# An eight-core decoder layer on Trainium2: last quad in pieces, cross residual on TensorE, split norms, and a new order of steps

## The chip, the cores and the metric

One Trainium2 chip, all 8 cores, each with the same program on two of the sixteen samples. The metric is the device time in microseconds of the slowest core. Each time below is one execution of the whole program, weights loaded from HBM included.

## What is computed

For each sample of 128 rows and 256 columns: a self attention (16 heads of 16, causal), a cross attention to a context of 128 rows (16 heads of 16, with biases), and two layers of a local block (8 heads of 64, with normalised and rotated queries and keys, causal, and a gated MLP of 682 hidden columns with GELU). Cut to what matters:

```python
x = x + self_attention(layernorm(x))
x = x + cross_attention(layernorm(x), ctx)
y = layernorm(x)
for l in range(2):
    h = shift_token(y)                       # second half of the columns moves down one row
    q, k, v = heads(h @ wqkv[l])
    q, k = l2norm(q) * qs[l], l2norm(k) * ks[l]
    q, k = rotary_xpos(q, k)
    y = y + softmax(8 * q @ k.T, causal) @ v @ wo[l]
    h = layernorm(shift_token(y)) * g[l] + b[l]
    a, c = split(h @ w1[l] + b1[l])
    y = y + (a * gelu(c)) @ w2[l] + b2[l]
return x + y
```

All matmuls are float32; only the causal mask is added in bfloat16.

## The kernel before

Rows lie on the 128 partitions. Each core has two samples, 0 and 1, that are worked on in turns so that one fills the waits of the other. Each sample has four banks of PSUM, `B[0]` to `B[3]`, which are pairs: `pair[0]` is banks 0 and 2, `pair[1]` banks 1 and 3.

Every engine's stream comes from one list, `ORDER`, written out by hand or by a search outside this file. A line such as `0: attend 1, read shares 1` names the sample and then steps with their phase (0 self, 1 cross, 2 and 3 the local layers). `follow` walks the list once for each engine, and each engine emits those steps that it has a function for. So `ORDER` is the order of issue on each engine, and semaphores with counted values do the rest: an engine that waits holds up all that stands behind it in its own stream.

**Self and cross attention (phases SELF and CROSS).** `transpose rows` turns the normalised rows on TensorE (L575), `read rows` copies them to SBUF on ScalarE (L1016). Queries and keys are projected transposed (L582), values by rows (L589). `self keys` (L869) and `context keys` (L878) spread the keys so that one operand serves two heads. `mask` adds the causal mask into the banks (L637). `scores` (L672) makes 16 heads as four quads, quad j in bank j. `maximum` (L893, VectorE) takes a negated row maximum for each head, `exponentials` (L1054, ScalarE) are four operations for each quad with the row sum accumulated, `row sums` (L906) their reciprocals for each quad, `spread shares` (L1126, GpSimd) writes them out for each column, `transposes` (L696) turns the probabilities back into the same bank, and `read transposes` (L912, VectorE) copies 512 columns to `pT`. `transpose shares` (L705) and `read shares` (L1071) bring the reciprocals to the layout of the output. `attend` (L717) then makes both halves of the output into bank 1, `read outputs` (L919) multiplies 256 columns by the shares, `output projection` (L744) projects them, and `add` (L938) adds the residual on VectorE: `X` for self, `XB` (`X` with the output bias, L1144, GpSimd) for cross. Then `statistics` (L835 to L840, VectorE), `deviations` (L1115, GpSimd, a power of -0.5) and `normalise` (L862).

**Local layers (phases 2 and 3).** Two groups of four heads. `project heads` (L752) puts queries and keys of a group into one bank of 512 columns, `squares` (L1075, ScalarE) and `sums` (L943, L946, VectorE) give the squared norms, `norms` (L1169, GpSimd) the power of -0.5 for 8 columns, queries and keys together. `rotate` (L953, L959) multiplies by a cosine table (one operation of 512 columns) and a sine table with halves swapped (two of 256), `add heads` (L964) adds both for queries and keys, `normalise keys` (L971) scales the keys, and `transpose heads` (L767) and `read heads` (L1083) turn them. The queries' norms go into the exponent as its scale. `project values`, `local values` (L1079), `mask` (L647), `scores` (L684), `maximum` (L896, L900), `attend` (L728) and the rest follow for each group. `rotary factors` (L1162, L1164, GpSimd) multiplies the tables by the scales, once.

**MLP.** `shift` (L773), `statistics`, `normalise`, `transpose hidden` (L778), `hidden rows` (L979), six tiles of `first layer` (L792), `gates` (L1092, ScalarE), `gated` (L988, VectorE), `second layer` (L801), `last sum` (L994).

**Loads.** SP issues all loads in one stream, in the order of use. Before the last rows of each layer's `w_2` it waits for `pad` (L1137, GpSimd, clears the rest of the tile) of both layers; the loads of layer 1 stand behind that wait.

```python
                sp.wait_ge(padded, DEPTH)
                sp.dma_start(w_2[l][0:REST, FT - 1, :], a["w_2"][l, FULL:HID, :]).then_inc(ld_w2[l], 16)
```

## Time and profile before

| | us |
|---|---|
| median of 3 runs | 149.39 |
| lowest and highest | 148.55, 150.16 |
| the profiled execution | 148.38 |
| its span on the slowest core | 146.8 |
| spans of all cores | 145.9 to 146.8 |

The span runs from the first to the last instruction of a core; what lies around it (1.6 us here) is start and end of the program. The granted clock of TensorE was 1.00 of full speed on seven cores and 0.998 on the one profiled. In the profile, a line number is that of the kernel, PE is TensorE's matmuls, PEld its weight loads, DVE VectorE, ACT ScalarE, POOL GpSimd, SPq the queue of SP. Matmuls overlap their neighbours: the sum of their mean durations is above the busy time.

### The profile page before, as it was taken

How to read it: one execution, taken by the hardware profiler on the slowest of the kernel's cores; microseconds unless marked ns; L12 is line 12 of the kernel's file. 1: busy time of each engine (PE TensorE's matmuls, PEld its weight loads, DVE VectorE, ACT ScalarE, POOL GpSimd, SP SyncE). 2: the span in 40 equal slices, each digit the busy share in tenths (PEclk: the TensorE clock that was granted, in tenths of full speed). 3: DMA queues.
4: the chain of work that ended last, by engine and by line, in shares of the span. 5: the costliest groups of instructions: out<-in, count | busy, mean ns of one | idle time of the engine just before them, and what ended most of it. 6: DMA issues, size and time to landing. Idle time of an engine off the chain costs nothing.

```text
span 146.8 us, 3455 instructions; the slowest of 8 cores (145.9 to 146.8 us)
## 1 busy us (share of the span) xinstructions
PE 131.4 (89%) x980; PEld 102.5 (70%) x980; DVE 93.1 (63%) x248; ACT 77.4 (53%) x291; POOL 38.7 (26%) x77
## 2 busy tenths in 40 slices
PE   5998889999687699699998899999999998899992
PEld 4575756866475487484775798999685676699991
DVE  0333678796888659978855555339769864655332
ACT  3112899723948821458787422332488978521430
POOL 6110012120157304606602030007305702450000
PEclk9999999999999999999999999999999999999999
DMA  3798899999994000000000000000000000000002
GB/s 68 154 316 225 231 297 225 294 290 369 339 307 154 4 0 0 4 0 0 0 4 0 2 0 0 4 0 0 2 4 0 0 2 0 4 0 0 0 4 71
DMA packets 6721, 12.40 MB, mean 84 GB/s; under 512 B 1756, under 2 KB 5552, under 8 KB 6192
## 3 DMA queue, kind: packets, MB, share of 16 engines
q1 hardware_dynamic: 6272, 12.06, 27.2%
q10 hardware_dynamic: 432, 0.13, 0.5%
q8 instruction: 9, 0.15, 0.4%
q14 instruction: 8, 0.07, 0.2%
HBM read 11.92 MB, written 0.26 MB: 83 GB/s over the span
## 4 chain that ended last, share of the span: by engine, by line
PE 59%; ACT 12%; DVE 10%; issue 9%; DMA 4%; POOL 3%; SPq 1%; DVEq 1%; ACTq 0%; POOLq 0%
PE pair L792 13%; PE pair L752 10%; ACT probs L1054 9%; PE pair L801 7%; PE pair L744 5%; DMA X<-in_x 4%; PE pair L696 3%; PE pair L717 3%; PE pair L684 3%; PE pair L728 2%; PE pair L672 2%; PE pair L582 2%; PE pair L705 2%; PE pair L767 2%; POOL rn L1169 2%
## 5 line engine op out<-in xcount | busy, mean ns | idle before, releaser
L1054 ACT ACTIVATE probs<-pair,negmax 128x128 f32<-128x128 f32 x64 | 22.6, 395 | 6.2 <-DVE negmax L893 6.2
L752 PE MATMUL pair<-w_qkv,xL 128*128 128x256 f32 (+1 forms) x80 | 23.0, 426 | 0.1
L792 PEld LDWEIGHTS pair<-hT,w 128*128 128x128 f32 (+1 forms) x176 | 21.9, 190 | 0.7
L792 PE MATMUL pair<-hT,w 128*128 128x128 f32 (+1 forms) x176 | 22.4, 275 | 0.0
L1169 POOL TENSOR_TENSOR rn<-ss,minus_half 128x8 f32<-128x8 f32 x8 | 14.2, 1772 | 29.0 <-DVE ss L946 29.0
L1092 ACT ACTIVATE gate<-pair,b 128x128 f32<-128x128 f32 (+1 forms) x24 | 8.7, 367 | 21.4 <-PE pair L792 21.4
L752 PEld LDWEIGHTS pair<-w_qkv,xL 128*128 128x128 f32 x80 | 14.3, 190 | 4.0 <-issue 2.6
L696 PE MATMUL pair<-ident,probs 128*128 128x128 f32 x96 | 14.4, 278 | 2.5 <-ACT probs L1054 2.4
L1126 POOL COPY share<-rec 128x64 f32<-128x64 f32 (+1 forms) x24 | 7.5, 321 | 29.9 <-DVE rec L906 29.9
L1054 ACT ACTIVATE probs<-pair,negmax,rn 128x128 f32<-128x128 f32 x32 | 14.3, 463 | 1.6 <-DVE negmax L900 1.6
L1054 ACT ACTIVATION_READ_ACCUMULATOR probs<-pair,negmax 128x1 f32 x64 | 15.0, 235 | 0.0
L696 PEld LDWEIGHTS pair<-ident,probs 128*128 128x128 f32 x96 | 10.6, 140 | 6.1 <-issue 5.5
L1115 POOL TENSOR_TENSOR rstd<-vare,minus_half 128x1 f32<-128x1 f32 x10 | 5.5, 547 | 30.7 <-DVE vare L840 30.7
L988 DVE SCALAR_TENSOR_TENSOR heads_T<-pair,b,gate 128x128 f32<-128x128 f32 x20 | 6.9, 348 | 10.1 <-ACT gate L1092 9.9
L893 DVE TENSOR_REDUCE negmax<-pair 128x4 f32<-128x512 f32 x16 | 10.4, 684 | 4.3 <-PE pair L672 4.3
L801 PE MATMUL pair<-w,heads_T 128*128 128x256 f32 x40 | 11.7, 385 | 0.0
L912 DVE COPY pT<-pair 128x512 f32<-128x512 f32 x16 | 10.6, 677 | 0.3 <-issue 0.3
L1075 ACT ACTIVATE sq<-pair 128x512 f32<-128x512 f32 x8 | 4.8, 604 | 9.8 <-PE pair L752 9.8
L744 PE MATMUL pair<-wo_loc,oT 128*128 128x256 f32 x32 | 7.9, 389 | 0.0
L943 DVE TENSOR_REDUCE ss<-sq 128x8 f32<-128x512 f32 x8 | 5.5, 682 | 3.0 <-ACT sq L1075 3.0
L801 PEld LDWEIGHTS pair<-w,heads_T 128*128 128x128 f32 x40 | 6.5, 191 | 0.5
L1054 ACT ACTIVATION_READ_ACCUMULATOR probs<-pair,negmax,rn 128x1 f32 x32 | 6.7, 209 | 0.0
(110 smaller groups left out, 230.2 us busy)
## 6 DMA issues: line engine op xcount, KB each, us to landing
w_qkv<-in_w_qkv SPq DMA_DIRECT2D x2, 1536.0 KB, 14.0
w<-in_w SPq DMA_DIRECT2D x2, 1386.0 KB, 13.7
w<-in_w SPq DMA_DIRECT2D x2, 640.0 KB
wo_loc<-in_wo_loc SPq DMA_DIRECT2D x2, 512.0 KB, 13.2
w_self<-in_w_self SPq DMA_DIRECT2D x3, 256.0 KB, 6.3
w_cross<-in_w_cross SPq DMA_DIRECT2D x1, 768.0 KB, 7.1
X<-in_x SPq DMA_DIRECT2D x2, 128.0 KB, 4.6
C<-in_ctx SPq DMA_DIRECT2D x2, 128.0 KB, 6.2
```

Source lines behind the costliest of these rows:

```text
L696: last = pe.transpose(to, m.probs[j][:, h, :], ident[:])
L744: last = pe.matmul(m.B[PROJ_BANK[phase]][:, 0:D], m.oT[:, t, :], w[:, t, :], start=t == 0, stop=t == tiles - 1)
L752: last = pe.matmul(bank[:, at:at + width], m.xL[:, k, :], w_qkv[l][:, k, col:col + width], start=k == 0, stop=k == KT - 1)
L792: last = pe.matmul(bank[0:n, at:at + P], w_1[l][:, k, col:col + n], m.hT[:, k, :], start=k == 0, stop=k == KT - 1)
L801: last = pe.matmul(m.B[2][:, 0:D], m.hid[f], w_2[l][:, f, :], start=f == 0, stop=f == FT - 1)
L893: dve.tensor_reduce(m.negmax[j][:], m.B[j].rearrange("p (h c) -> p h c", h=QUAD), AX.X, ALU.max, negate=True).then_inc(m.s_negmax_ready, 1)
L912: dve.tensor_copy(m.pT[j][:].rearrange("p h c -> p (h c)"), m.B[j]).then_inc(m.s_pT_ready[j], 1)
L988: dve.scalar_tensor_tensor(m.hid[f][0:nf, :], bank[0:nf, 0:P], b_1[0:nf, l, 0, f:f + 1], m.gate[f % 3][0:nf, :], ALU.add, ALU.mult).then_i ...
L1054: last = act.activation(m.probs[j][:, h, :], block, ACT.Exp, scale=scale, bias=m.negmax[j][:, h:h + 1], accum_out=m.rsum[j][:, h:h + 1])
L1092: act.activation(m.gate[f % 3][0:nf, :], bank[rows, at:at + P], ACT.Gelu, bias=b_1[rows, l, 1, f:f + 1]).then_inc(m.s_gate_ready, 1)
L1126: pool.tensor_copy(to, rec).then_inc(m.s_spread, 1)
L1169: pool.tensor_tensor(m.rn[:, g].rearrange("p w h -> p (w h)"), m.ss[:, g].rearrange("p w h -> p (w h)"), minus_half[:], ALU.pow).then_inc( ...
```

## The change

- Self and cross attention: the last quad is done in two pieces. Its exponentials signal after two heads and after four; the first two heads are transposed into bank 2 and copied by VectorE (256 columns), the last two into bank 3 (`last transposes`) and copied by ScalarE (`read last transposes`).
- Reciprocals and shares come in two groups (six heads and two of each half) in place of four quads; in the local layers, one for each group as before. `rsum` and `rec` are one tile.
- The attention output goes into two banks, one for each half, the second after the shares have been read out of its bank; outputs are multiplied and projected by halves.
- Cross queries go into banks 0 and 1, each half signalled by itself.
- The cross residual: `residual` puts `XB` into the projection's bank by a matmul with the identity, statistics and normalisation read that bank, and `add` copies it to `X` afterwards.
- Context copies (both samples) and sample 1's self query copy move from ScalarE to VectorE.
- Local layers: the sine table is written for all four heads, so `rotate` has one sine operation of 512 columns in place of two of 256. VectorE adds the keys only (`add keys`); GpSimd adds the queries (`add queries`); the norms are two operations of 4 columns (`key norms`, `query norms`).
- The first MLP tile waits for each half of its input by itself.
- Self keys are loaded and projected ahead of self queries. Some banks change (`ROWS_BANK`, `OUT_BANK`, `PROJ_BANK`). `Y` takes the place of `C`.
- `ORDER` is new all through. `pad` moves from the self stage behind the first key norms of the local layer.
- `SUMS_ON_SCALAR` and `SUMS_ON_POOL` are empty, so the paths that they switch on emit nothing.

```diff
-ROWS_BANK = (2, 1, 2, 2)
-OUT_BANK = (1, 1, (0, 1), (0, 1))
+ROWS_BANK = (2, 1, 3, 2)
+OUT_BANK = ((1, 0), (1, 0), (0, 1), (0, 1))
 SCALE_BANK = (0, 0, (2, 3), (2, 3))
-PROJ_BANK = (0, 0, 2, 2)
+PROJ_BANK = (1, 2, 2, 2)
+PIECES = 5
+PIECES_BEFORE = (0, 5, 10, 12)
+LAST_READS = 2
+CONTEXT_ON_VECTOR = (0, 1)
+QUERIES_ON_VECTOR = (1,)
...
 # the list, from the scores of self attention to those of cross (sample 0)
+0: mask 0 3, mask 0 2, scores 0, exponential table 1
+1: transpose context
+0: maximum 0 0
+1: project self keys
+0: maximum 0 1, exponentials 0 0
+1: project self queries, self keys, project self values
+0: maximum 0 2, exponentials 0 1, maximum 0 3, transposes 0 0
+1: read context, self queries
+0: exponentials 0 2
+1: mask 0 2
+0: transposes 0 1
+1: mask 0 0, mask 0 1
+0: read transposes 0 1
+1: self values
+0: read transposes 0 0, exponentials 0 3, transposes 0 2
+1: mask 0 3
+0: read transposes 0 2
+1: scores 0
+0: row sums 0 0, row sums 0 1, spread shares 0 0, transposes 0 3
+1: maximum 0 0
+0: spread shares 0 1, last transposes 0, transpose shares 0, read transposes 0 3, read last transposes 0
+1: maximum 0 1
+0: read shares 0
+1: exponentials 0 0
+0: attend 0, read outputs 0 0, read outputs 0 1, output projection 0 0
+1: exponentials 0 1, maximum 0 2
+0: output projection 0 1
...
 # the local projections of sample 0
+0: pad, normalise keys 0 0
+1: output projection 1 1
+0: query norms 0 0
+1: statistics 2
+0: transpose heads 0 0, project values 0, read heads 0 0
...
 # the end of the attention of a local layer
+1: read shares 2 1, output projection 2 0
+0: normalise 3
+1: read outputs 2 1
+0: transpose hidden 0
+1: output projection 2 1
...
@@ loads
             sp.dma_start(samples[0].X[:], a["x"][0]).then_inc(samples[0].s_x_in, 16)
+            sp.dma_start(w_self[:, :, D:2 * D], a["w_self"][:, :, D:2 * D]).then_inc(ld_self_k, 16)
             sp.dma_start(w_self[:, :, 0:D], a["w_self"][:, :, 0:D]).then_inc(ld_self_q, 16)
-            sp.dma_start(w_self[:, :, D:2 * D], a["w_self"][:, :, D:2 * D]).then_inc(ld_self_k, 16)
@@ TensorE
             def cross_q(m):
                 pe.wait_ge(m.s_xT_ready, 2)
-                project_T(m.B[0], w_cross, 0, m.xT).then_inc(m.s_wq_bank, 1)
+                for t in range(KT):
+                    for k in range(KT):
+                        last = pe.matmul(m.B[t][:, 0:P], w_cross[:, k, t * P:(t + 1) * P], m.xT[:, k, :],
+                                         start=k == 0, stop=k == KT - 1)
+                    last.then_inc(m.s_wq_bank, 1)
@@ mask of a local layer, group 0
                     pe.wait_ge(m.s_xT_ready, 2 * phase)
+                    if phase == LOCAL0:
+                        pe.wait_ge(m.s_added, ADD_CROSS)
@@ transposes of the last quad
+                else:
+                    pe.wait_ge(m.s_pT_ready[j - 1], phase + 1)
+                    for h in range(2):
+                        last = pe.transpose(m.B[j - 1][:, h * P:(h + 1) * P], m.probs[j][:, h, :], ident[:])
                 last.then_inc(m.s_pT_bank, 1)
+            def transpose_last(m, phase):
+                pe.wait_ge(m.s_probs_ready, PIECES_BEFORE[phase] + PIECES)
+                for h in range(2):
+                    last = pe.transpose(m.B[QUAD - 1][:, h * P:(h + 1) * P], m.probs[QUAD - 1][:, 2 + h, :], ident[:])
+                last.then_inc(m.s_pT_bank, 1)
@@ attend_wide
                 for t in range(KT):
+                    if t == 1:
+                        pe.wait_ge(m.s_scale_ready, SHARES_BEFORE[phase] + 1)
                     for e in range(2):
                         for i in range(QUAD):
                             rows, at = slice(i * PAIR, (i + 1) * PAIR), t * P + i * PAIR
-                            last = pe.matmul(m.B[1][rows, t * P:(t + 1) * P], values[:, e, at:at + PAIR],
+                            last = pe.matmul(m.B[OUT_BANK[phase][t]][rows, 0:P], values[:, e, at:at + PAIR],
                                              m.pT[i][:, 2 * t + e, :], start=e == 0, stop=e == 1)
-                last.then_inc(m.s_av_bank, 1)
+                    last.then_inc(m.s_av_bank, 1)
@@ the residual
+            def residual(m):
+                pe.wait_ge(m.s_xb_ready, 1)
+                pe.wait_ge(m.s_pT_ready[QUAD - 1], LAST_READS * (CROSS + 1))
+                pe.matmul(m.B[PROJ_BANK[CROSS]][:, 0:D], ident[:], m.XB[:], start=True, stop=False)
@@ first_layer
+                        if f == 0 and at == 0:
+                            pe.wait_ge(m.s_hT_ready, KT * l + k + 1)
@@ VectorE
-                    pieces = [((m.Y if n == LN_LOCAL else m.xn)[:], m.X[:])]
+                    pieces = [((m.Y if n == LN_LOCAL else m.xn)[:], rows_before(m, n))]
...
                 if phase == CROSS:
-                    dve.wait_ge(m.s_xb_ready, 1)
+                    dve.tensor_copy(m.X[:], m.B[PROJ_BANK[CROSS]][:, 0:D]).then_inc(m.s_added, 1)
+                    return
...
-                for w in range(2):
-                    part = slice(w * HALF, (w + 1) * HALF)
-                    swapped = x[:, part].rearrange("p (h a c) -> p h a c", h=QUAD, a=2)[:, :, ::-1, :]
-                    factor = rots[l][:, w, 1, :].rearrange("p (a c) -> p a c", a=2).unsqueeze(1)
-                    dve.tensor_tensor(m.rb[g][:, part].rearrange("p (h a c) -> p h a c", h=QUAD, a=2), swapped,
-                                      factor.broadcast_to([P, QUAD, 2, DH // 2]), ALU.mult).then_inc(m.s_rotated, 1)
+                swapped = x.rearrange("p (h a c) -> p h a c", h=2 * QUAD, a=2)[:, :, ::-1, :]
+                dve.tensor_tensor(m.rb[g].rearrange("p (h a c) -> p h a c", h=2 * QUAD, a=2), swapped,
+                                  rots_sin[l][:].rearrange("p w h (a c) -> p (w h) a c", a=2), ALU.mult).then_inc(m.s_rotated, 1)
...
-                dve.tensor_tensor(m.ra[g], m.ra[g], m.rb[g], ALU.add).then_inc(m.s_summed, 1)
+                dve.tensor_tensor(m.ra[g][:, HALF:], m.ra[g][:, HALF:], m.rb[g][:, HALF:], ALU.add).then_inc(m.s_summed, 1)
@@ GpSimd
+            def norms(m, w, l, g):
+                pool.wait_ge(m.s_sumsq, sums_done(m, l, g))
+                pool.tensor_tensor(m.rn[:, g, w], m.ss[:, g, w], minus_half[:, 0:QUAD], ALU.pow).then_inc(
+                    (m.s_rq_ready, m.s_rk_ready)[w], 1)
+            def add_queries(m, l, g):
+                pool.wait_ge(m.s_rotated, 2 * (GROUPS * l + g + 1))
+                pool.tensor_tensor(m.ra[g][:, 0:HALF], m.ra[g][:, 0:HALF], m.rb[g][:, 0:HALF], ALU.add).then_inc(m.s_q_ready, 1)
...
+def rows_before(m, n):
+    return m.B[PROJ_BANK[CROSS]][:, 0:D] if n == LN_LOCAL else m.X[:]
```

## Rows read from the trace of the kernel before

**Rows 1.** The page, part 1: busy time of each engine, share, instructions.
```profile
PE 131.4 (89%) x980; PEld 102.5 (70%) x980; DVE 93.1 (63%) x248; ACT 77.4 (53%) x291; POOL 38.7 (26%) x77
```

**Rows 2.** Windows: PE, PEld, DVE, ACT, POOL busy, clock, DMA share, GB/s.
```profile
0.00:51.41 51.41, 42.90 (x360) 31.87 (x361) 33.28 (x88) 29.97 (x151) 13.23 (x50) 1.00 0.78 234
51.41:96.32 44.91, 42.15 (x308) 33.23 (x309) 29.94 (x81) 22.01 (x66) 11.44 (x14) 1.00 0.01 1
96.32:146.80 50.48, 46.37 (x314) 37.42 (x312) 29.84 (x81) 25.44 (x74) 13.99 (x15) 0.99 0.02 6
```

**Rows 3.** Timeline of TensorE, first stage: start, us, what, [idle before, releaser].
```profile
13.07 1.15 PE L672 MATMUL pair<-wide,qT 32*128 32x256 f32 x16
...
21.80 0.63 PE L696 MATMUL pair<-ident,probs 128*128 128x128 f32 x4 [0.44 <-ACT probs L1054]
...
24.30 1.08 PE L717 MATMUL pair<-pT,V 128*32 128x128 f32 x32
...
26.08 1.10 PE L744 MATMUL pair<-wo_self,oT 128*128 128x256 f32 x4
...
30.18 0.41 PE L575 MATMUL pair<-ident,xn 128*128 128x128 f32 x2
...
33.53 1.15 PE L672 MATMUL pair<-wide,qT 32*128 32x256 f32 x16
...
51.41 1.96 PE L752 MATMUL pair<-w_qkv,xL 128*128 128x256 f32 x8
```

**Rows 4.** Timeline of TensorE, local layer 0: the two largest gaps.
```profile
60.68 0.38 PE L647 MATMUL pair<-mask,ident 128*128 128x256 bf16 x2 [1.13 <-ACT heads_T L1083]
...
81.78 0.41 PE L778 MATMUL pair<-ident,xn 128*128 128x128 f32 x2 [0.61 <-DVE xn L862]
```

**Rows 5.** Timeline of VectorE and ScalarE in the self stage.
```profile
10.82 0.41 DVE L862 TENSOR_SCALAR xn<-X,mv,rstd 128x256 f32<-128x256 f32 x1 [0.51 <-POOL rstd L1115]
11.29 0.68 DVE L869 TENSOR_TENSOR wide<-pair,own 128x512 f32<-128x512 f32 x1
...
18.15 0.45 ACT L1031 ACTIVATE qT<-pair 128x256 f32<-128x256 f32 x1
...
23.48 0.68 DVE L912 COPY pT<-pair 128x512 f32<-128x512 f32 x1
...
28.21 0.44 ACT L1026 COPY Vc<-pair 128x128 f32<-128x128 f32 x2
```

**Rows 6.** Groups of instructions by line and shape: busy us, mean ns, idle before.
```profile
L1054 ACT ACTIVATE probs<-pair,negmax 128x128 f32<-128x128 f32 x64 | 22.6, 395 | 6.2 <-DVE negmax L893 6.2
L959 DVE TENSOR_TENSOR wide<-pair,rots 128x256 f32<-128x256 f32 x16 | 5.9, 413 | 0.0
L964 DVE TENSOR_TENSOR wide<-wide 128x512 f32<-128x512 f32 x8 | 5.5, 691 | 0.4
L1169 POOL TENSOR_TENSOR rn<-ss,minus_half 128x8 f32<-128x8 f32 x8 | 14.2, 1772 | 29.0 <-DVE ss L946 29.0
L1115 POOL TENSOR_TENSOR rstd<-vare,minus_half 128x1 f32<-128x1 f32 x10 | 5.5, 547 | 30.7 <-DVE vare L840 30.7
L1144 POOL TENSOR_TENSOR XB<-X,b_o 128x256 f32<-128x256 f32 x2 | 1.5, 726 | 0.0
L1164 POOL TENSOR_TENSOR rots<-rot,qks 128x32 f32<-128x32 f32 x8 | 1.8, 251 | 0.0
```

**Rows 7.** Timeline of VectorE and GpSimd in layer 1, one meeting.
```profile
101.52 0.68 DVE L964 TENSOR_TENSOR wide<-wide 128x512 f32<-128x512 f32 x1
...
102.38 0.69 DVE L971 TENSOR_TENSOR wide<-wide,rn 128x256 f32<-128x256 f32 x1
...
101.75 1.02 POOL L1148 TENSOR_TENSOR XB<-Y,b 128x256 f32<-128x256 f32 x1
```

**Rows 8.** The padding on GpSimd, and a layer's largest load.
```profile
22.24 0.56 POOL L1137 MEMSET w<- 128x256 f32 x2
...
w_qkv<-in_w_qkv SPq DMA_DIRECT2D x2, 1536.0 KB, 14.0
```

More of the change, by code:

```diff
@@ L146 @@
-1: output projection 0
-0: maximum 1 2
-1: add 0
-0: exponentials 1 1
-1: statistics 1
+0: output projection 0 1
+1: transposes 0 0
+0: add 0, context value projection
+1: exponentials 0 2
+0: statistics 1
+1: transposes 0 1
+0: context key projection
+1: maximum 0 3
+0: deviations 1, context values, spread bias
+1: exponentials 0 3, transposes 0 2
+0: normalise 1
+1: row sums 0 0, read transposes 0 2
+0: transpose rows 1, output bias, context keys 0, read rows 1
+1: row sums 0 1
+0: context keys 1, cross projection, add output bias, cross queries
@@ L225 @@
-0: transposes 2 1
-1: mask 2 0
-0: row sums 2 1, read transposes 2 1
-1: normalise keys 0 1, scores 2 0
-0: spread shares 2 1, read shares 2 0
-1: transpose heads 0 1, maximum 2 0
-0: transpose shares 2 1
-1: read heads 0 1
-0: attend 2 1, read outputs 2 0, read shares 2 1
-1: exponentials 2 0, mask 2 1
+1: add queries 0 1, sums 0 1, transpose heads 0 0
+0: maximum 2 1, attend 2 0
+1: read heads 0 0, key norms 0 1, local values 0, mask 2 0, add keys 0 1
+0: exponentials 2 1
+1: query norms 0 0
@@ L235 @@
+0: row sums 2 0
+1: scores 2 0, normalise keys 0 1, maximum 2 0, transpose heads 0 1
+0: spread shares 2 0, transpose shares 2 0
+1: read heads 0 1
+0: row sums 2 1, transposes 2 1, spread shares 2 1, read shares 2 0
+1: mask 2 1, query norms 0 1
+0: read transposes 2 1, read outputs 2 0
+1: scores 2 1, exponentials 2 0
+0: attend 2 1
+1: maximum 2 1
+0: transpose shares 2 1, output projection 2 0, read shares 2 1
+1: exponentials 2 1
 0: read outputs 2 1
-1: scores 2 1
-0: output projection 2 0
@@ L323 @@
[L323 to L332 removed]
+0: rotate 1 1, key norms 1 1, query norms 1 0, add keys 1 1, transpose heads 1 0
+1: squares 1 0
+0: normalise keys 1 1
+1: project heads 1 1
+0: query norms 1 1, local values 1
+1: rotate 1 0
+0: read heads 1 0, add queries 1 1, mask 3 0
@@ new lines @@
+1: sums 1 0, squares 1 1, add queries 1 0
+0: scores 3 0
+1: add keys 1 0
+0: transpose heads 1 1
+1: key norms 1 0
+0: maximum 3 0
+1: project values 1
+0: read heads 1 1, exponentials 3 0
+1: normalise keys 1 0, rotate 1 1, transpose heads 1 0
+0: mask 3 1
+1: read heads 1 0, sums 1 1
+0: scores 3 1
+1: add queries 1 1, local values 1
+0: transposes 3 0, maximum 3 1
+1: mask 3 0, key norms 1 1
+0: read transposes 3 0
+1: scores 3 0, add keys 1 1
+0: exponentials 3 1, attend 3 0, row sums 3 0
@@ L333 @@
+1: normalise keys 1 1
+0: spread shares 3 0
+1: maximum 3 0, transpose heads 1 1, query norms 1 0
+0: transpose shares 3 0
+1: read heads 1 1
+0: transposes 3 1
+1: query norms 1 1
+0: read shares 3 0, row sums 3 1, read transposes 3 1
+1: mask 3 1
+0: read outputs 3 0
+1: scores 3 1, exponentials 3 0
+0: spread shares 3 1, attend 3 1
+1: maximum 3 1
+0: transpose shares 3 1, output projection 3 0, read shares 3 1
+1: exponentials 3 1
 0: read outputs 3 1
-1: scores 3 1
-0: output projection 3 0
```

546 lines of the change are left out of this document (266 added, 280 removed).

## The prediction

> **What bounds the kernel now.** First the busy shares of the page: TensorE is busy for 131.4 of 146.8 us, VectorE 93.1, ScalarE 77.4, GpSimd 38.7 [rows 1]. So the end is set by TensorE, and there are only two ways to gain: fewer columns on TensorE, or less idle time in front of it. Then the same by stage [rows 2]: up to the first local projection (51.41 us) TensorE is busy 42.90 of 51.41 us, idle 8.5; in the first local layer (51.41 to 96.32) 42.15 of 44.91, idle 2.8; in the second 46.37 of 50.48, idle 4.1, of which about 2.6 is the tail behind the last matmul (last sum and store). The reader is to see that the layers are nearly full and that the self and cross attention are not: there two samples of work don't cover a chain that goes from TensorE over VectorE, ScalarE and back for each quad of heads. Then TensorE's timeline of that first stage [rows 3], which gives the marks that I walk below, and the two largest gaps of the layers [rows 4]. The profiled execution took 148.38 us with a span of 146.8; the median of the runs is 149.39, that is 1.0 above. I sum on the profiled one and carry that 1.0 over.
>
> **TensorE's own work** hardly changes. Added are two matmuls of 256 columns (the residual of cross attention, one per sample); four such matmuls took 1.10 us [rows 3], so 0.2 to 0.28 each, together +0.4 to +0.6. Cross queries in two banks, the last quad in two pieces and the attention in two banks have the same matmuls as before. So the whole gain has to come out of the idle time: 8.5 less the 2 or so before the first projections can start, plus some 4 in the layers. It can't pass about 10 us.
>
> **VectorE and GpSimd.** Adding the keys alone halves an add of 512 columns: 8 x (0.69 - 0.42), -2.2 us of VectorE (0.69 is the wide add; for 256 columns I take 0.41, the multiply of that width [rows 6]). The full sine table makes one operation of 512 columns of two of 256: 2 x 0.413 against 0.69, -0.14 each, -1.1 over eight. Reciprocals go from 24 to 16, small operations, -1 at most. The last quad's copies shrink to half on VectorE (0.68 for 512 columns [rows 5]), -0.3 each, -1.2 over four; the other half is a copy on ScalarE, some 0.4 each. Against that stand two context reads and one query copy that come over from ScalarE (0.45 there [rows 5]), +1.2, and the outputs multiplied in two halves, +0.8 or so. In sum VectorE saves some 3 us, most of it in the layers, where it isn't the bound. GpSimd pays: adding the queries is 256 columns from two inputs, 0.73 each [rows 6]; the norms are two operations of 4 columns for one of 8. The trace has 0.547 for 1 column and 1.772 for 8 [rows 6]; the 4-column form lies between, and I take 1.07 on the line through both. So per group 0.73 + 2 x 1.07 - 1.77 = +1.1, over eight groups +9 us (bounds +0.4 and +20), on an engine that is free for 108 us. The sine table's factors are now 4 heads wide: 8 operations of 128 columns, which lie between 0.25 (32 columns) and 0.73 (256) [rows 6]; I take 0.46, so the eight grow from 2.0 to 3.7 us (bounds 2.0 and 5.8). Queued behind it on GpSimd is the deviation of sample 0 for the first local layer. By the walk below the block, with its four cosine operations, runs from 38.9 to some 43.8 and the deviation is wanted at 44.8; at the upper bound it comes about 1 us late.
>
> **The moved weights.** The padding of the last MLP rows stood at 22.24 [rows 8] and now stands behind the first key norms, near 53. SP waits for it, and behind that wait queue all loads of the second layer. The largest takes 14.0 us to land [rows 8], with 5 us of issues ahead of it: near 72, and it is wanted near 91. The MLP rows themselves are wanted near 80. Cost nothing; in return the first stage has less traffic, which I also price at nothing. Swapping the two self loads costs nothing, since the keys' weights now land where the queries' did.
>
> **The walk through the self and cross stage** (measured marks in [rows 3], durations in [rows 5, 6]). Each step is the later of its inputs and its place in the queue.
> - Scores of sample 0: now 13.07. The own-head keys are ready at 9.3 instead of 12.0 (VectorE did them at 11.29, behind sample 1's normalisation at 10.82 [rows 5]). But the masks still need the context and the values, both near 11.8: start 12.5, -0.5.
> - Fourth quad's exponentials: their transposes started at 21.80. With two copies of sample 1 (query and context, 0.45 each but overlapping [rows 5]) gone from ScalarE, -1.1.
> - Output projection of sample 0: now 26.08. Today the fourth copy is behind a maximum (23.48), the context key projection stands ahead of attention, and the attention (24.30, 1.08 us) is multiplied as one block. After: half transposes, copies of 256 columns on two engines at once, no projection in between, first half of the projection under the second half of attention: start 23.1, end 24.1 against 27.2, -3.1.
> - Transposed rows for cross: 30.18 becomes 27.1; but ScalarE first ends sample 1's exponentials, which don't move (28.1, the copy behind them starts at 28.21 [rows 5]): rows read at 28.5, query pieces at 29.1 and 29.6, cross scores of sample 0 at 30.1 against 33.53, -3.4.
> - Four quads of exponentials at 1.4 us each (22.6 us over 16 quads [rows 6]), sample 1's rows between them, then attention, residual under it, statistics straight from the bank (that takes the add, some 0.5 us, out of the chain): first local projection at 46.9 against 51.41, -4.5.
>
> **The layers.** The gap of 1.13 at 60.68 [rows 4] is there because sample 0's values are projected and read ahead of its transposed heads; the new order projects them behind the transposes, so the read of the heads is under 1.7 us of matmuls: -1.1. The gap of 0.61 at 81.78 and its tail (layer 1 has one like it) is filled by sample 1's first output projection, which now comes first: -0.9 each with the wait per half of the MLP input. Elsewhere TensorE is full, and the order of full work is worth nothing. The walk ends at -4.5 - 1.1 - 0.9 - 0.9 + 0.5 = -6.9.
>
> A walk of this kind loses no handover, and VectorE would have to be busy 33 of the 38 us between 9 and 47; it is busy 33.3 in a stage that lasts 51.4 now [rows 2], and in it every early wait in its queue holds up the rest. I therefore keep two thirds: -3.0 in the first stage, -0.8 for the gap, -0.7 for each of the two transitions, +0.4 for the residuals: -4.8. That is 143.6 for a profiled execution, and 144.6 for the median.
>
> **Rivals.**
> - *The walk holds in full*: -6.9, 142.5. For it: none of its steps is shorter than a measured row. Against it: VectorE's load. 0.16.
> - *VectorE takes the place of the idle time*: cross maxima, copies and halves of outputs of both samples meet in one queue, and of the 4.5 only 1 us comes through, with 1.2 from the layers: 147.2. For it: 87% load in the walk. Against it: it had 33.3 of 51.4 and the new order starts it 2 us sooner. 0.12.
> - *The change doesn't shorten the end*: the second stage is so full that sample 1, whose exponentials don't move, fixes the pace, and what sample 0 gains waits: 148.4 to 149.4. Against it: the scores of sample 1 also follow sample 0's shorter block. 0.06.
> - *GpSimd's chain takes over, slower than before.* In the layers the transposed heads now wait for the queries' add and the key norms on GpSimd. What decides is whether TensorE stands idle at those eight transposes. If it does, each costs the add, 0.8 us: 8 x 0.8 = 6.4, and 144.6 + 6.4 = 151.0; the break-even is at six of eight. For it: the two engines hold each other up when both read two inputs from SBUF: with VectorE's add at 101.52 for 0.68 us, GpSimd's add at 101.75 took 1.02 where alone it takes 0.73, and VectorE's multiply at 102.38, of a width that takes 0.41 elsewhere, took 0.69 and ended with it [rows 6, 7]. Against it: the second layer is full of matmuls around those transposes. 0.08. The Trainium skill, "SBUF — State Buffer", section "SBUF: two separate sides", has this as an exclusive lock: a VectorE operation with two SBUF inputs and a GpSimd one that reads SBUF exclude each other for the whole instruction. By that rule, the trace agrees, and moving the queries' add to GpSimd while the keys' add stays on VectorE invites the lock eight times more.
>
> **How the numbers follow.** 0.58 for the forecast of 144.6, whose own range is 143 to 146.3. A measurement of this kernel tells about 1% from no change, 1.5 us (its runs went from 148.55 to 150.16). Faster by over 1%: 0.58 + 0.16 + half of the VectorE case = 0.80. Within 1%: the other half, and most of the third and an edge of the fourth = 0.11. Slower: 0.09. The range reaches from beyond the full walk, 141.5, to 148.0, beyond the VectorE case; what lies above is no change and the slower case.
>
> **What would show it.** Right: first 256-column local projection at 47 to 49 us, cross scores of sample 0 near 31, no idle time over 0.5 us ahead of the first local mask, POOL norms of 4 columns near 1.07, 4 to 5 us less TensorE idle time, two matmuls more. Wrong: local scores that wait for transposed heads behind GpSimd; rotary factors ending after 44.8 with TensorE idle behind them; VectorE over 90% busy between 20 and 45 us while TensorE waits; a new gap in the MLP of either layer; a second-layer projection that waits for its weights.

## The result, and the profile after

| us | before | after |
|---|---|---|
| median of 4 runs each, one chip | 149.18 (148.55 to 150.16) | 144.24 (144.13 to 144.36) |
| ratio, 95% interval | | 0.9664 [0.9608, 0.9719] |
| the profiled execution | 148.38 | 144.36 |
| spans of its cores, median | 145.9 to 146.8, 146.35 | 141.7 to 142.8, 142.55 |

3.4% faster, 4.9 us by the medians and 3.8 by the spans. From the first scores to the last matmul it is 4.1 (medians of the cores, 130.5 and 126.4): the first scores of the profiled execution stood 0.3 later after than before. The forecast was 144.6. It was composed of 143.6 for a profiled execution and 1.0 carried over to the median; the profiled execution came at 144.36 and the median at 144.24. So the sum of my terms, -4.8, was 0.8 too large against the -4.0 of the profiled executions, and the 1.0 was not there after. That the forecast came within 0.4 us is luck: two errors met. In the experiments below single cores often show a lower clock for a few us and a run is then about 1 us longer, so beside each ratio stands the span of those cores whose mean clock was 0.998 or more.

The page after, part 1, against [rows 1]:

```profile
PE 130.8 (92%) x984; PEld 102.8 (72%) x984; DVE 90.3 (63%) x239; ACT 77.3 (54%) x292; POOL 46.5 (33%) x85
```

TensorE's work is what it was, VectorE has 2.8 us less, GpSimd 7.8 more. The windows of core 5 after (the core that [rows 2] show), cut at its own marks: the first local projection, and that of layer 1.

```profile
0.00:49.26 49.26, 41.87 (x359) 31.49 (x359) 33.19 (x84) 28.87 (x146) 13.10 (x39) 1.00 0.54 157
49.26:92.76 43.50, 42.50 (x312) 33.26 (x313) 28.76 (x80) 23.49 (x77) 16.48 (x24) 1.00 0.33 99
92.76:142.60 49.84, 46.43 (x316) 37.73 (x314) 28.26 (x77) 24.83 (x71) 16.97 (x22) 1.00 0.02 7
```

TensorE's idle time went from 8.5, 2.8 and 4.1 us [rows 2] to 7.4, 1.0 and 3.4: 3.6 less in all, half of it in layer 0. The rest, 0.6, is busy time. TensorE's timeline on core 5 after, at the marks of [rows 3] and [rows 4]:

```profile
13.07 1.15 PE L683 MATMUL pair<-wide,qT 32*128 32x256 f32 x16
...
24.12 1.11 PE L768 MATMUL pair<-wo_self,oT 128*128 128x256 f32 x4
...
28.20 0.41 PE L579 MATMUL pair<-ident,xn 128*128 128x128 f32 x2
...
31.58 1.15 PE L683 MATMUL pair<-wide,qT 32*128 32x256 f32 x16 [0.49 <-DVE qT L933]
...
49.26 1.97 PE L783 MATMUL pair<-w_qkv,xL 128*128 128x256 f32 x8 [0.29 <-ACT xL L1075]
...
58.28 0.38 PE L658 MATMUL pair<-mask,ident 128*128 128x256 bf16 x2
...
139.26 0.59 PE L833 MATMUL pair<-w,last_hid 128*128 128x256 f32 x2
```

The stretches between marks, before and after, are: to the first scores 13.07 and 13.07; from there to the self output projection 13.01 and 11.05; to the rows of cross attention 4.10 and 4.08; to its scores 3.35 and 3.38; from those to the first local projection 17.88 and 17.68. But the new order also moves work across these marks, so their lengths alone don't tell what an edit gave. The windows of the two longest stretches do, before:

```profile
13.07:26.08 13.01, 11.61 (x121) 8.78 (x121) 9.04 (x21) 10.86 (x61) 1.68 (x7) 1.00 0.86 235
...
33.53:51.41 17.88, 13.93 (x130) 10.24 (x131) 14.38 (x38) 12.85 (x70) 6.78 (x24) 1.00 0.67 229
```

and after:

```profile
13.07:24.12 11.05, 9.85 (x110) 7.22 (x109) 7.97 (x17) 7.69 (x42) 0.58 (x2) 1.00 0.71 204
...
31.58:49.26 17.68, 14.80 (x163) 11.18 (x163) 14.82 (x37) 12.39 (x66) 7.21 (x19) 1.00 0.28 105
```

The self stretch is 1.96 shorter, but TensorE's idle time in it fell by 0.20 only (1.40 to 1.20). The rest is work that now stands behind the mark, above all the context key projection of sample 0 (8 matmul records, 1.13 us). The cross stretch is 0.20 shorter, but its idle time fell by 1.07 (3.95 to 2.88), and 0.87 more of work lies in it: sample 1's self attention (32 records) started at 32.30, ahead of the mark, and now starts at 33.02, behind it. Behind the first stage the first MLP tile came 2.8 us earlier in layer 0 (83.82 and 81.01), 4.1 earlier in layer 1 (128.37 and 124.23), and the last matmul 4.3 earlier (143.55 and 139.26). The gap of 1.13 ahead of the first local mask [rows 4] is gone.

GpSimd by groups after, against [rows 6]:

```profile
L1263 POOL TENSOR_TENSOR rn<-ss,minus_half 128x4 f32<-128x4 f32 x16 | 16.5, 1038 | 2.9 <-DVE ss L1001 2.9
...
L1268 POOL TENSOR_TENSOR wide<-wide 128x256 f32<-128x256 f32 x8 | 6.1, 762 | 22.0 <-DVE wide L1011 21.8
```

The norms of 4 columns take 1.038 us (1.07 forecast), the added queries 0.762 (0.73). Its timeline on core 5 shows the rotary factors, and the deviation queued behind them:

```profile
40.55 0.88 POOL L1256 TENSOR_TENSOR rots_sin<-rot,qks 128x128 f32<-128x128 f32 x2
...
43.87 0.88 POOL L1256 TENSOR_TENSOR rots_sin<-rot,qks 128x128 f32<-128x128 f32 x2
46.78 0.55 POOL L1187 TENSOR_TENSOR rstd<-vare,minus_half 128x1 f32<-128x1 f32 x1 [2.03 <-DVE vare L874]
```

The block ends near 44.7 and GpSimd then waits 2.03 us for VectorE's variance: the deviation was not held up.

### The profile page after: what moved, and what is told of

It is laid out like the page before. It is cut to its first block, busy times and chain, and to the rows that moved or that the text cites. A ratio compares the mean times of both kernels' runs of the same rounds, so it can differ in the third digit from the quotient of the medians.

```text
span 142.8 us, 3507 instructions; the slowest of 8 cores (141.7 to 142.8 us)
## 1 busy us (share of the span) xinstructions
PE 130.8 (92%) x984; PEld 102.8 (72%) x984; DVE 90.3 (63%) x239; ACT 77.3 (54%) x292; POOL 46.5 (33%) x85
## 4 chain that ended last, share of the span: by engine, by line
PE 73%; ACT 11%; DVE 6%; issue 6%; POOL 1%; DVEq 0%; ACTq 0%; POOLq 0%
PE pair L783 15%; PE pair L824 14%; ACT probs L1114 9%; PE pair L833 7%; PE pair L768 7%; PE pair L841 4%; PE pair L695 3%; PE pair L798 3%; PE pair L704 2%; PE pair L683 2%; PE pair L741 2%; PE pair L579 2%; PE pair L726 1%; PE pair L586 1%; PE pair L658 1%
## 5 line engine op out<-in xcount | busy, mean ns | idle before, releaser
L1263 POOL TENSOR_TENSOR rn<-ss,minus_half 128x4 f32<-128x4 f32 x16 | 16.5, 1038 | 2.9 <-DVE ss L1001 2.9
L1268 POOL TENSOR_TENSOR wide<-wide 128x256 f32<-128x256 f32 x8 | 6.1, 762 | 22.0 <-DVE wide L1011 21.8
L833 PE MATMUL pair<-w,heads_T 128*128 128x256 f32 x40 | 10.6, 380 | 0.0
L963 DVE COPY pT<-pair 128x512 f32<-128x512 f32 (+1 forms) x16 | 9.3, 611 | 1.8 <-PE pair L707 0.9
L768 PE MATMUL pair<-wo_loc,oT 128*128 128x256 f32 x32 | 8.7, 393 | 0.6 <-DVE oT L970 0.4
L707 PE MATMUL pair<-ident,probs 128*128 128x128 f32 x48 | 7.1, 274 | 1.1 <-ACT probs L1114 1.1
L1155 ACT COPY heads_T<-pair 128x512 f32<-128x512 f32 x8 | 4.8, 595 | 5.9 <-PE pair L798 5.9
L970 DVE TENSOR_TENSOR oT<-pair,scale 128x128 f32<-128x128 f32 (+1 forms) x16 | 5.7, 355 | 3.4 <-ACT scale L1135 2.7
L1135 ACT COPY scale<-pair 128x256 f32<-128x256 f32 x12 | 4.6, 380 | 5.6 <-PE pair L726 5.4
L1215 POOL COPY share<-rec 128x192 f32<-128x192 f32 (+1 forms) x8 | 2.3, 290 | 15.6 <-DVE rec L956 15.6
```

What stands on the lines that cost most here:

```text
L707: last = pe.transpose(m.B[j][:, h * P:(h + 1) * P], m.probs[j][:, h, :], ident[:])
L768: last = pe.matmul(m.B[PROJ_BANK[phase]][:, 0:D], m.oT[:, t, :], w[:, t, :], start=t == 0 and phase != CROSS, stop=t == tiles - 1)
L833: last = pe.matmul(m.B[2][:, 0:D], m.hid[f], w_2[l][:, f, :], start=f == 0, stop=f == FT - 1)
L963: dve.tensor_copy(m.pT[j][:, 0:heads].rearrange("p h c -> p (h c)"), m.B[bank][:, 0:heads * P]).then_inc(m.s_pT_ready[j], 1)
L1263: pool.tensor_tensor(m.rn[:, g, w], m.ss[:, g, w], minus_half[:, 0:QUAD], ALU.pow).then_inc((m.s_rq_ready, m.s_rk_ready)[w], 1)
L1268: pool.tensor_tensor(m.ra[g][:, 0:HALF], m.ra[g][:, 0:HALF], m.rb[g][:, 0:HALF], ALU.add).then_inc(m.s_q_ready, 1)
```

## Experiments

Each kernel is the changed one with one thing put back, unless said otherwise. They ran on two chips (the last four rows on one, the rest on the other), with the kernel before beside them on both. The span is the median of the cores in the profiled execution; for the kernel before it is that of all its executions, 146.8 on either chip. In the measurement above the spans were 146.35 and 142.55, of one execution each. By the experiments' spans the change is worth 4.2 us. The mark of one core shifts by up to 0.5 us from run to run (the first scores of core 5 stood between 12.78 and 13.27), so marks are best compared as distances from the first scores.

| kernel | median | ratio to before | span, cores at full clock |
|---|---|---|---|
| the kernel before | 149.22 to 150.16 | 1 | 146.8 |
| the changed kernel again | 145.63 | 0.977 [0.9718, 0.9823] | 142.6 |
| new order, operations of before | 155.32 | 1.0348 [1.0242, 1.0454] | 151.05 (two cores) |
| old order, new operations | 159.45 to 174.06 | - | 151.6 (three cores, other executions) |
| the same, last quad whole | 151.10 | 1.0138 [1.0059, 1.0218] | 147.6 |
| last quad whole | 146.57 | 0.9795 [0.9724, 0.9867] | 143.0 |
| residual on VectorE | 147.05 | 0.9826 [0.9753, 0.9898] | 143.6 |
| outputs whole | 148.37 | 0.9938 [0.9915, 0.9961] | 145.1 |
| add, norms and sine of before | 149.53 | 1.0008 [0.9966, 1.0049] | 146.4 |
| norms joint | 148.92 | 0.9971 [0.9937, 1.0005] | 145.55 |
| add on VectorE | 146.06 | 0.9778 [0.9727, 0.9828] | 143.15 |
| padding early | 145.75 | 0.9749 [0.9694, 0.9805] | 142.4 |
| sample 1's cross rows on VectorE | 146.91 | 0.9847 [0.9811, 0.9882] | 143.2 |

**The new order with the operations of before.** Put back: the add of queries and keys as one, the norms of 8 columns, the narrow sine, the residual on VectorE, the outputs, cross queries and MLP input as wholes, and the last quad whole. What stays new are the order, the banks, the reciprocals in two groups and the copies moved to VectorE.

> The new order with the operations of the kernel before: one add for queries and keys on VectorE, norms in one operation, the sine multiply in two, cross residual on VectorE, the last quad in one piece, outputs, cross queries and hidden rows waited for as a whole. My theory (the chain operations and the order each bring about half of the 4.9 us): 146 to 147.5. Rival 'the order alone brings it': 144 to 144.8. Rival 'the operations bring it, the order nothing': 148.5 to 149.5.

All three missed: by the spans 8.45 us above the changed kernel, and 4.25 above the one before. TensorE's timeline on core 0 (clock 1.000) shows three kinds of waits; two of them:

```profile
51.15 0.41 PE L578 MATMUL pair<-ident,C 128*128 128x128 f32 x2 [2.00 <-DVE C L893]
...
121.45 0.63 PE L795 MATMUL pair<-ident,wide 128*128 128x128 f32 x4 [1.12 <-DVE wide L1022]
```

The first stage ends with a wait of 2.00 us for the normalised rows; in the layers the transposed heads wait for the scaled keys, 0.54 to 1.14 us at five places. The third kind stands ahead of the output projections: 0.76, 0.76, 1.37 and 1.14. This order alone is no gain at all. Whether another order of the old operations is better than the one before wasn't tried.

**The old order with the new operations.** The list of before, with its steps replaced one for one (`last transposes` behind `transposes`, the residual ahead of the cross output projection, key norms ahead of query norms, and so on); one step, the addition of the output bias, had to move. Two of its lines:

```diff
-1: read transposes 0 1, transposes 0 3
+1: read transposes 0 1, transposes 0 3, last transposes 0
...
-1: squares 0 1, add heads 0 0, norms 0 0
+1: squares 0 1, add keys 0 0, add queries 0 0, key norms 0 0, query norms 0 0
```

> All new operations in the order of the kernel before, pieces put where the whole step stood (one step moved, the addition of the output bias, because of a wait in a circle). My theory: 146.5 to 148, since the pieces lie on the chain of the first stage in the old order too. Rival 'the order alone': 149 or more, as the new waits come without places that fit them. Rival 'the operations alone': 144 to 145.

My range missed, and the rival of 149 or more held: every run took over 159 us. In the profiled one all cores were at a mean clock of 0.957 to 0.989. The three cores at full clock in the other executions have spans of 151.4 to 151.7, some 4.8 above before; what the runs take beyond that goes with the lower clock. TensorE's timeline on core 7:

```profile
22.13 0.41 PE L718 MATMUL pair<-ident,probs 128*128 128x128 f32 x2 [1.21 <-DVE pT L970]
...
31.13 0.41 PE L718 MATMUL pair<-ident,probs 128*128 128x128 f32 x2 [2.44 <-DVE pT L970]
```

The two heads that are now transposed into bank 2 need that bank copied first, and in the old order VectorE does that copy late. So I took that part out alone:

> The order of the kernel before with all new operations but the last quad in pieces. In the old order with pieces TensorE waited 1.21, 2.44, 0.94 and 1.44 us for bank 2 to be copied before it could turn the first half of the last quad. My theory: without that wait the first local projection comes 4 to 6 us sooner than with it (57.0), at 51 to 53, and the kernel ends at 147 to 150, about the time of the kernel before. Rival 'the operations alone bring the gain': 144 to 145.5. Rival 'the old order can't use any new operation': 151 or more.

151.10, ratio 1.0138: by the median just what the rival gave, by the spans 0.8 us above before (147.6 and 146.8). The pieces were 4.0 of the 4.8, by these few cores. The rest of the new operations gives nothing in this order: the medians of the cores at full clock have the first local projection 38.35 us behind the first scores, 38.36 in the kernel before, and the wait ahead of the local mask is there as before (1.08 us on core 1). So the old order, with the steps replaced as here, can't use the new operations.

**The changed kernel again**, the yardstick for all that follow:

> The changed kernel unchanged, as the yardstick for the other runs on this chip. By its own time it is 144.1 to 144.6, or up to 1% longer if this chip is slower, with the before kernel longer by the same share.

By the spans 142.6, the same as in the measurement above (142.55); the median is 1.4 higher, and that of the kernel before is not, so this expectation missed.

**The last quad whole.**

```diff
-LAST_READS = 2
+LAST_READS = 1
-                    pe.wait_ge(m.s_pT_ready[j - 1], phase + 1)
-                    for h in range(2):
-                        last = pe.transpose(m.B[j - 1][:, h * P:(h + 1) * P], m.probs[j][:, h, :], ident[:])
+                    pe.wait_ge(m.s_probs_ready, PIECES_BEFORE[phase] + PIECES)
+                    for h in range(QUAD):
+                        last = pe.transpose(m.B[j][:, h * P:(h + 1) * P], m.probs[j][:, h, :], ident[:])
```

> The changed kernel with the last quad of self and cross attention in one piece: four transposes after all four exponentials, one copy of 512 columns on VectorE, none on ScalarE. By my walk the piece is worth some 0.5 us on each of the chains that pass it, of which two lie on the path: 144.8 to 145.5, with TensorE's first local projection 0.8 us later. Rival 'covered': within 0.2 us of the changed kernel, 144.0 to 144.5.

0.4 us by the spans, between the theory and the rival, and the first local projection came no later (49.42 and 49.46). In the self stage the pieces bring 0.24: on core 5 the attention's wait for the copies is 0.18 us in pieces and 0.44 whole, and it starts 1.53 us behind the fourth quad's transposes in pieces (21.56 to 23.09), 1.77 whole (21.34 to 23.11).

**The residual on VectorE**, `add` ahead of the statistics as before.

```diff
-0: statistics 2
+0: add 1, statistics 2
-                                     start=t == 0 and phase != CROSS, stop=t == tiles - 1)
+                                     start=t == 0, stop=t == tiles - 1)
-    return m.B[PROJ_BANK[CROSS]][:, 0:D] if n == LN_LOCAL else m.X[:]
+    return m.X[:]
```

> The changed kernel with the cross residual added by VectorE ahead of the statistics, and no residual matmul. By the prediction the add is 0.5 us on the chain of each sample, and the two matmuls cost 0.4 of TensorE: sample 0's first local projection comes 0.4 to 0.5 us later, the end 0 to 0.5 us later, 144.2 to 144.8. Rival 'the residual matmul only costs': 143.8 to 144.1.

1.0 us, above the range. On TensorE's timeline of core 5 the wait for the normalised rows is 1.13 us (0.66 in the yardstick):

```profile
48.31 0.41 PE L578 MATMUL pair<-ident,C 128*128 128x128 f32 x2 [1.13 <-DVE C L895]
```

That is 0.47 more, about the add's 0.42. From the cross scores to the first local projection core 5 took 18.14 us (31.30 to 49.44) against 17.67 (31.79 to 49.46), and from there to its first MLP tile 32.46 against 31.75: the larger part is lost behind the first local projection, where TensorE now waits 0.36 us for sample 1's normalised rows (59.20).

**The outputs of self and cross attention as one whole.** They are still multiplied and projected by halves, but each waits for both.

```diff
-                dve.wait_ge(m.s_av_bank, 2 * phase + g + 1)
+                dve.wait_ge(m.s_av_bank, 2 * phase + (2 if phase <= CROSS else g + 1))
-                pe.wait_ge(m.s_oT_ready, 2 * phase + g + 1)
+                pe.wait_ge(m.s_oT_ready, 2 * phase + (2 if phase <= CROSS else g + 1))
```

> The changed kernel in which both halves of the attention output, and then both halves of the projection, are waited for as a whole. All undone, the waits of TensorE ahead of the output projections were 0.76, 0.76, 1.37 and 1.14 us. My theory: these four waits come back, 0.5 to 0.8 us each, and two to three of them lie on the path: +1.5 to +2.5 us, of which 1.5 is there at the first local projection. Rival 'covered by the other sample': within 0.3 us.

2.5 us. TensorE's timeline on core 1: a wait ahead of three of the four output projections, and behind the third of them 0.9 more for the normalised rows (0.66 in the yardstick).

```profile
24.73 1.10 PE L768 MATMUL pair<-wo_self,oT 128*128 128x256 f32 x4 [0.76 <-DVE oT L970]
...
35.68 1.10 PE L768 MATMUL pair<-wo_self,oT 128*128 128x256 f32 x4 [0.76 <-DVE oT L970]
...
46.52 1.10 PE L768 MATMUL pair<-wo_cross,oT 128*128 128x256 f32 x4 [0.74 <-DVE oT L970]
...
50.20 0.41 PE L579 MATMUL pair<-ident,C 128*128 128x128 f32 x2 [1.53 <-DVE C L896]
```

**The three edits of the local layers put back**: one add, norms of 8 columns, narrow sine.

> The changed kernel with only the three edits of the local layers undone: one add of 512 columns on VectorE, norms of 8 columns in one operation, the sine multiply in two; GpSimd adds nothing. The run with all edits undone stood 9 us above on an undisturbed core, of which 3.4 were there at the first local projection and the rest came in the layers, in front of the transposed heads. My theory now (the split norms and the shared add are what lets the new order hold in the layers): +4 to +5.5 us over the changed kernel, all of it behind 50 us, with TensorE idle ahead of the transposed heads. Rival from the prediction, 'GpSimd's chain costs': faster than the changed kernel by 0 to 2 us. Rival 'order alone': within 0.5 us.

3.8 us, a little under the range: by the spans 3.8 of the 4.2 are gone, ratio 1.0008. The first local projection stood at 49.27 (49.46 in the yardstick), so all of it is lost behind it. Two of the three were then put back alone.

```diff
-                pool.tensor_tensor(m.rn[:, g, w], m.ss[:, g, w], minus_half[:, 0:QUAD], ALU.pow).then_inc(
-                    (m.s_rq_ready, m.s_rk_ready)[w], 1)
+                pool.tensor_tensor(m.rn[:, g].rearrange("p w h -> p (w h)"), m.ss[:, g].rearrange("p w h -> p (w h)"),
+                                   minus_half[:], ALU.pow).then_inc(m.s_rk_ready, 1)
```

> The changed kernel with the norms of queries and keys in one operation of 8 columns again, the queries' add still on GpSimd. With all three local edits undone the undisturbed span rose from 142.5 to 146.4, TensorE idle ahead of the transposed heads for 0.5 to 1.1 us at five places. My theory: the keys' norms are what these wait for, 1.77 in place of 1.04 us behind the queries' add: span +2.5 to +4. Rival 'the shared add is what counts': +0 to +1.

2.95 us by the norms alone. One group of layer 1, on core 5 with joint norms, GpSimd and then VectorE:

```profile
113.66 1.65 POOL L1263 TENSOR_TENSOR rn<-ss,minus_half 128x8 f32<-128x8 f32 x1 [0.17 <-DVE ss L1001]
...
115.41 0.52 DVE L1023 TENSOR_TENSOR wide<-wide,rn 128x256 f32<-128x256 f32 x1 [0.51 <-POOL rn L1263]
```

and in the yardstick:

```profile
111.13 1.02 POOL L1263 TENSOR_TENSOR rn<-ss,minus_half 128x4 f32<-128x4 f32 x1 [0.17 <-DVE ss L1001]
...
112.49 0.42 DVE L1023 TENSOR_TENSOR wide<-wide,rn 128x256 f32<-128x256 f32 x1
```

From the start of the norms to that of the scaled keys it is 1.75 us joint and 1.36 split. On TensorE's timeline the transposed heads behind them wait 0.96 us joint,

```profile
116.08 0.63 PE L798 MATMUL pair<-ident,wide 128*128 128x128 f32 x4 [0.96 <-DVE wide L1023]
```

and in the yardstick 0.20:

```profile
113.06 0.63 PE L798 MATMUL pair<-ident,wide 128*128 128x128 f32 x4 [0.20 <-DVE wide L1023]
```

Five such waits of 0.6 to 0.96 us stand in the run with joint norms, 3.8 us in sum.

The kernel before has joint norms and no such wait, and its timeline tells why. GpSimd and VectorE on core 5, sample 0, layer 0:

```profile
55.29 1.65 POOL L1169 TENSOR_TENSOR rn<-ss,minus_half 128x8 f32<-128x8 f32 x1 [3.69 <-DVE ss L946]
...
57.91 0.42 DVE L971 TENSOR_TENSOR wide<-wide,rn 128x256 f32<-128x256 f32 x1
```

and in the changed kernel:

```profile
54.36 1.06 POOL L1263 TENSOR_TENSOR rn<-ss,minus_half 128x4 f32<-128x4 f32 x1 [0.17 <-DVE ss L1001]
...
55.52 0.42 DVE L1023 TENSOR_TENSOR wide<-wide,rn 128x256 f32<-128x256 f32 x1 [0.48 <-POOL rn L1263]
```

Before, the sums stand ahead of the rotation in six of the eight groups, so here the norms were done at 56.94, beside it, 1 us before the keys were scaled. In the new order the rotation comes first in six, the five with the waits among them, so the norms are the last thing that the keys wait for. By this, splitting them gains in the new order and should gain nothing in the old one; the split alone wasn't tried there.

```diff
-                dve.tensor_tensor(m.ra[g][:, HALF:], m.ra[g][:, HALF:], m.rb[g][:, HALF:], ALU.add).then_inc(m.s_summed, 1)
+                dve.tensor_tensor(m.ra[g], m.ra[g], m.rb[g], ALU.add).then_inc(m.s_summed, 1)
```

> The changed kernel with one add of 512 columns for queries and keys on VectorE, GpSimd adds nothing, norms split. VectorE loses 8 x 0.27 us, GpSimd's queue is 0.76 us shorter ahead of each key norm. My theory: the two nearly cancel, span -0.3 to +0.7. Rival 'the shared add is what counts': +2 to +4. Rival from the prediction 'GpSimd holds the heads up': -1 or better.

0.55 us; the queries' add on GpSimd is a small gain, not the loss that I had a rival for. The sine alone was not put back: 0.3 of the 3.8 is left for it and for what the three cost together.

**The padding back in the self stage**, behind `spread shares 0 1`.

> The changed kernel with the padding back in the self stage, behind the second group of shares, so that SP passes its wait near 22 us and layer 1's weights come in the first stage. By the prediction the place of the padding is worth nothing: span within 0.3 us, first local projection within 0.2 us of the changed kernel. Rival 'the loads disturb the first stage': first local projection 0.5 us or more later. Rival 'the padding holds up the query norms': span 0.3 us or more shorter.

No difference: the last matmul of core 5 started at 139.68 in both.

**An attempt to go further.** The largest wait left in the first stage (0.89 us, core 5, near 40) is sample 1's cross rows, read by ScalarE behind sample 0's exponentials. VectorE reads them instead.

```diff
-1: context keys 0, transpose rows 1
+1: context keys 0, transpose rows 1, read rows 1
+                dve.wait_ge(m.s_x_bank, phase + 1)
+                dve.tensor_copy(m.xT[:].rearrange("p t c -> p (t c)"), m.B[ROWS_BANK[phase]][:, 0:D]).then_inc(m.s_xT_ready, 1)
```

> An attempt to go on: sample 1's transposed rows for cross attention are copied by VectorE, right behind its first context keys, in place of ScalarE, where they wait for sample 0's last exponentials. TensorE waits 0.89 us for them at 40 us. If that wait is on the path: cross projection of sample 1 and all behind it 0.3 to 0.45 us sooner, span 142.1 for 142.5. Rival 'VectorE's queue takes it back': scores of sample 1 at 42.0 as now, span unchanged or up to 0.3 longer, as the copies of sample 0's probabilities come 0.33 us later.

Slower by 0.6, more than the rival gave. The query projection of sample 1 came 0.35 earlier (39.70 for 40.05), its scores 0.17 later (42.16 for 41.99) and the first local projection 0.44 later (49.90 for 49.46): the copy stands ahead of work that VectorE owes to both samples, and TensorE now waits 0.38 us for sample 0's shares (41.22). No kernel tried beats the changed one by more than 0.2 us of span.

## Why the prediction was right, and where not

**Sign and size.** Right in sign, and the time fell in the forecast's own range, closer to its centre than the terms deserve. The cause as a whole, TensorE's idle time, held: 3.6 of 4.2 us on core 5. Of the signs that I named, the first local projection came at 49.26 (47 to 49 forecast), the cross scores at 31.58 (near 31), the first local mask has no wait, and the idle time fell by 3.6 (4 to 5 forecast).

**The residual: +0.4 forecast, 1.1 measured.** A line counts matmul records, and one float32 matmul of 256 columns is two of them: the four of [rows 3] are the two matmuls of one projection. So a residual matmul takes 0.54 us (43.87 to 44.41 on core 5), both together 1.1, and the page has four records more, not two.

**The first stage: -3.0 forecast, -2.15 measured.** The walk gave -4.5. Its self part, 26.08 to 23.1, came to 24.12, two thirds of it: the scores stayed at 13.07 (12.5 in the walk) and the fourth quad's transposes came 0.42 sooner and not 1.1. From them to the output projection the walk had 4.28 fall to 2.4, and it fell to 2.74, so this step was nearly right. In the cross part I priced -1.1 from its scores to the first local projection, and got -0.2, although the idle time there did fall by 1.07. What I left out is sample 1. TensorE on core 5 before: sample 1's cross scores, then sample 0's attention.

```profile
42.90 1.15 PE L672 MATMUL pair<-wide,qT 32*128 32x256 f32 x16 [0.26 <-issue]
...
44.35 1.08 PE L717 MATMUL pair<-pT,Vc 128*32 128x128 f32 x32
```

and after, with the residual and the output projection:

```profile
41.78 1.15 PE L683 MATMUL pair<-wide,qT 32*128 32x256 f32 x16 [0.17 <-issue]
42.86 1.08 PE L741 MATMUL pair<-pT,Vc 128*32 128x128 f32 x32
43.87 0.70 PE L777 MATMUL pair<-XB,ident 128*128 128x256 f32 x2
44.41 1.14 PE L768 MATMUL pair<-wo_cross,oT 128*128 128x256 f32 x4
```

Sample 0's scores came 1.95 sooner, sample 1's only 1.12, and sample 0's attention stands behind those in TensorE's stream: so 0.83 of the gain was lost there. Behind it the moved shares, the halves and the missing add won 1.03 back (0.37, 0.24 and 0.42 by the marks), and the stage ended 2.15 sooner. This is my third rival, sample 1 fixing the pace, in small. It is read from the marks; no run moved sample 1's self attention ahead to prove it. Keeping two thirds of the walk was the right habit, and half would have been right here.

**The layers: -0.8, -0.7 and -0.7 forecast, about -2.05 measured.** I took the gap at 60.68 and the two transitions, and the reason was right: these three gaps (1.13, 0.61 and 0.57 us) are gone, 2.31 of the 2.5 us by which TensorE's idle time in the layers fell. The step that failed is "GpSimd pays": I worked out what the split norms cost GpSimd (right within 0.03 us each) and gave them no gain. Without them the new order has new waits in place of the old gaps, and the gain in the layers would not be there: they are the largest single edit put back, 2.95 us. I had both durations, 1.77 for the joint norms and 1.07 for the keys' alone, 0.7 us on the path; what I didn't look at is that the new order puts the norms on the path. Five of the eight groups waited for them, not all.

**"The order of full work is worth nothing."** Refuted. With the operations of before the new order loses 8.45 us against the changed kernel, and with the order of before the new operations (but for the last quad) lose 0.8 against the kernel before. Put back in the new order the parts cost 3.8 (the three local edits together, 2.95 of it norms and 0.55 add), 2.5 (outputs), 1.0 (residual) and 0.4 (last quad): 7.7 of 8.45. The rest is for the cross queries, the MLP input and what the parts cost together, none of them tried alone. So the parts don't each save their share against the kernel before; they pay for an order that starts steps earlier.

**The rivals.** *The walk in full* fell by the marks. *VectorE takes the place of the idle time* and *it doesn't shorten the end* fell too, the latter but for the cross stage. *GpSimd's chain takes over*, six of eight transposes waiting for the add: its mechanism was looked at alone, and moving the add back costs 0.55 instead of saving. The meeting of two engines is real. GpSimd and VectorE on the slowest core after, both with two inputs from SBUF:

```profile
98.92 0.97 POOL L1268 TENSOR_TENSOR wide<-wide 128x256 f32<-128x256 f32 x1 [14.01 <-DVE wide L1011]
98.88 0.42 DVE L1016 TENSOR_TENSOR wide<-wide 128x256 f32<-128x256 f32 x1
```

That add took 0.97 us, one that began under VectorE's scaling of keys 0.78, and the median of the eight is 0.73. That is the exclusive lock that the Trainium skill, "SBUF — State Buffer", section "SBUF: two separate sides", describes; the trace agrees, but of the eight new adds only two met it. Beside four of the others VectorE ran the sums, with one input from SBUF, and they took 0.72 to 0.73. (In the prediction I read VectorE's multiply at 102.38 as ending with GpSimd's add; it ended 0.30 us later, 103.07 for 102.77.)

**What cost nothing.** The padding (0 measured), the rotary factors (0.44 us each, 0.46 forecast, GpSimd idle behind them) and the loads stand as forecast.

## What to carry to other kernels

An order of issue and the operations in it are one design: price an edit in the new order, by what waits there without it, and not in the old one. When an operation on a free engine is split, look at which half is on the path in the order that it will stand in, and credit what that half comes earlier, beside what the split costs. A walk along one sample has to name the other sample's steps that stand ahead in each queue: here sample 0 won 1.95 us in the self attention, and 0.83 of it went where its attention stands behind sample 1's scores. And a stretch between two marks is read with the busy time in it, since an order moves work across marks.

## What was not expected of the chip

On the chips of the experiments the granted clock of single cores went from 1.00 to 0.50 of full speed, which is 1.2 GHz of 2.4, for some 3 us, in the runs looked at between 48 and 56 us. The windows of core 2 in the run with the three local edits put back (us, busy time of PE, PEld, DVE, ACT, POOL, clock, DMA share, GB/s):

```profile
46.00:48.00 2.00, 0.67 (x5) 0.50 (x6) 1.52 (x5) 1.90 (x12) 0.55 (x1) 1.00 0.01 4
48.00:50.00 2.00, 1.71 (x9) 1.39 (x10) 2.00 (x5) 1.49 (x9) 0.34 (x1) 0.85 0.01 4
50.00:52.00 2.00, 2.00 (x6) 1.55 (x6) 0.49 (x2) 0.35 (x2) 0.24 (x1) 0.50 0.00 0
52.00:54.00 2.00, 2.00 (x12) 1.73 (x11) 0.94 (x3) 1.12 (x3) 0.00 (x0) 0.80 0.00 0
```

and of core 3 in the same run:

```profile
46.00:48.00 2.00, 0.70 (x5) 0.42 (x4) 1.62 (x5) 2.00 (x13) 0.55 (x1) 1.00 0.01 4
...
50.00:52.00 2.00, 2.00 (x14) 1.80 (x13) 1.12 (x4) 1.16 (x6) 0.24 (x1) 1.00 0.00 0
```

Core 2 was busy for 0.67 us of two before its clock fell, core 3 for 0.70 and kept it; 6 matmuls passed where core 3 had 14, and the span was 147.7 for 146.4. So on core 2 the sparse stretch at the end of cross attention cost 1.3 us beyond its idle time. What decides between two cores so alike stays open.
